# ScalarE's order inside a pipelined attention loop: the copy of one half tile's outputs placed ahead of the next half tile's exponential

## The chip, the cores and the metric

The kernel runs on one core of one Trainium2 chip. The metric is the time on the device of one execution, in microseconds (us). The engines are TensorE (PE in the profile; PEld is its weight load), VectorE (DVE), ScalarE (ACT), GpSimd (POOL) and SyncE (SP). Each works through its own program strictly in order, and they hand work over with semaphores.

## The reference

A batch of 64 sequences of 64 rows of 256 numbers goes through two pairs of layers: `x = x + attention1(experts1(x))`, then `x = x + experts2(attention2(x))`. The change is in attention2, whose work is pipelined with the routing of experts2:

```
# attention2: 16 heads of 64, one key and one value head for all, one extra "null" key
xn = layernorm(x, g_in);  q = (xn @ Wq) * 64**-0.5;  k, v = split(xn @ Wkv)
k, v = concat(null_k, k), concat(null_v, v)
sim  = q @ k.T + concat(null_bias, attn_bias)        # causal and padding mask
attn = softmax(sim, axis=-1)                          # 64 queries x 65 keys
out  = layernorm((attn @ v) @ Wo, g_out)
# experts2: route each row to 8 of 64 experts, plus a shared expert
routed = sum over the 8 chosen experts of weight * (relu(out @ up)**2 @ down)
return routed + relu(out @ shared_up)**2 @ shared_down
```

## The kernel before

The kernel is written engine by engine, with an order laid out by hand and semaphores with constant counts. After experts1 and attention1 come attention2 with its routing, and then the pass over the routed rows (`slot_experts`), which starts only when attention2's block of code has ended on all engines.

attention2 cuts the 4096 rows into 32 tiles of 128 rows (two sequences). A tile's 16 heads are worked in two halves, so there are `M` = 64 half tiles, numbered `m`. Eight half tiles make a block: `b = m // 8`, and `i = m % 8` is called the position here. Each engine runs one loop over `m`, and in turn `m` it does a fixed set of steps for the half tiles around `m`, then extra work that depends on the position. The extra work is, for block `b+1`, its queries, keys and values, and for the blocks before, the routing of their rows ("ages" counted in turns since the block ended) and the sending of routed rows to `x_slots`. When the half tiles are done, 19 more turns finish the routing.

The chain of one half tile, with the lines that the rows show:

- PE `scores(m)` (L1143), which waits until VectorE has read the scores of half tile m-1.
- DVE `shift(m)`: add the bias (L1567), row maxima (L1572), subtract them (L1573).
- ACT `exponential(m)` (L1338), in place, signals `e_ready`.
- DVE `row_sums(m)`: sum (L1578) and reciprocal (L1579). It waits for `e_ready`.
- POOL `normalize(m)` (L1092).
- PE `transpose_p(m)` (L1153): the probabilities, transposed into a bank of PSUM.
- ACT `transposed(m)` (L1343): copies them out.
- PE `outputs(m)` (L1162): probabilities times values, into PSUM bank 0.
- ACT `output(m)` (L1349): copies bank 0 out to `oT`, adding the null value as a bias.
- For each second half tile, PE `project(n)` (L1173), which waits for `output(2n+1)`, and DVE `projected(n)` (L1587 to L1589).

In turn `m`, PE issues `transpose_p(m)`, `outputs(m-1)`, `scores(m+2)`, then extra work, and in even turns `project(m/2 - 1)`. DVE does `shift(m+1)`, in odd turns `projected`, then `row_sums(m+1)`, then routing. ACT does `transposed(m)`, `exponential(m+1)`, `output(m-1)`, then extra work. POOL does `normalize(m+1)`, in odd turns the next bias and mask (L1084), then up to four sends (L1103).

Extra work in PE's two spare banks of PSUM is opened, filled and freed in a fixed order. PE's queries (L1213), for example, wait at position 7 until DVE has copied the ranks out (L1672), and at position 3 until ACT has copied features out (L1412). L1402 is a square root on ACT at position 1. The exponential that follows it needs another table of functions, so the program has an ACT_TABLE_LOAD ahead of it.

Of the kernel before, what the change touches and what calls it, by code (L numbers as in the profile page):

```python
# [92 lines left out]
def wait(eng, sem, value):  # L93

    if not (isinstance(value, int) and value <= 0):
        eng.wait_ge(sem, value)
# [17 lines left out]
def build(nc, x, xT, condT, cond, bias2, mask, w1gate, w1up, w1down, wtT, wgT,  # L114
# [3 lines left out]
    with ctx:  # L118
# [732 lines left out]
        def attention2(ph, flat):  # L851
# [135 lines left out]
            M = NB * HB  # L987
# [23 lines left out]
            def routed(m):  # L1011
                return [(r, m - HB * (r + 1)) for r in (m // HB - 1, m // HB - 2, m // HB - 3) if 0 <= r < NB]
# [317 lines left out]
            def scalar_program(act):  # L1330
# [5 lines left out]
                def exponential(m):  # L1336
                    act.wait_ge(s_sh, m + 1)
                    act.activation(sc[:, m % 2], sc[:, m % 2], ACT.Exp).then_inc(e_ready, 1)  # L1338

                def transposed(m):  # L1340
                    act.wait_ge(pT_ps, m + 1)
                    wait(act, o_ps, m - 1)
                    act.copy(pT[:, m % 2].rearrange("p j q -> p (j q)"), ps[:, 6 + m % 2, :]).then_inc(pT_sb, 1)  # L1343

                def output(m):
                    g = m % 2
                    act.wait_ge(o_ps, m + 1)
                    wait(act, yo_ps, m // 2)
                    act.activation(oT[:, 4 * g:4 * g + 4, :].rearrange("p j q -> p (j q)"), ps[:, 0, :], ACT.Identity,  # L1349
                                   bias=vnull[:, 0:1]).then_inc(oT_sb, 1)  # L1350

                def normalized(b, u):
                    if not 1 <= b < NB:
                        return
                    act.wait_ge(dev_known, 1 if b < 5 else 2)
                    if ("X", b - 1, u) in place:
                        bank, count = place["X", b - 1, u]
                        act.wait_ge(filled[bank], count)
                    for a in range(2):
                        n = b * TPB + 2 * u + a  # L1360
                        act.activation(xb[:, 2 * u + a, :], acc[:, n, :], ACT.Identity, bias=negm[:, n:n + 1]
                                       ).then_inc(centred, 1)
                    act.wait_ge(centred, 4 * (b - 1) + 2 * u + 2)
                    for a in range(2):
                        n = b * TPB + 2 * u + a
                        last = act.activation(xb[:, 2 * u + a, :], xb[:, 2 * u + a, :], ACT.Copy, scale=rstd[:, n:n + 1])
                    last.then_inc(xb_half, 1)

                def features(b, u):
                    if not present(("X", b, u)):  # L1370
                        return
                    src, done = source(("X", b, u))
                    for c in range(C):
                        last = act.activation(xT_[:, c, u * 2 * P:(u + 1) * 2 * P], src[:, c * 2 * P:(c + 1) * 2 * P],
                                              ACT.Copy, scale=gin[:, c:c + 1])
                    last.then_inc(done, 1)

                def keys_values(b, u):
                    if not present(("KV", b, u)):
                        return  # L1380
                    src, done = source(("KV", b, u))
                    act.copy(k[:, 4 * u:4 * u + 4, 0:S], src[:, 0:2 * P].rearrange("p (s k) -> p s k", s=4))
                    for s in range(2):
                        for h in range(2):
                            last = act.copy(
                                v[h * S:(h + 1) * S, 4 * u:4 * u + 4, :].rearrange("p (t s) d -> p t s d", s=2)[:, :, s, :],
                                src[s * S:(s + 1) * S, 2 * P:2 * P + 2 * DH2].rearrange("p (t d) -> p t d", t=2))
                    last.then_inc(done, 1)

                def queries(b, u, jj):  # L1390
                    if not present(("Q", b, u, jj)):
                        return
                    src, done = source(("Q", b, u, jj))
                    act.activation(q[:, 2 * jj:2 * jj + 2, u * 2 * P:(u + 1) * 2 * P],
                                   src.rearrange("p (j t) -> p j t", j=2), ACT.Copy, scale=DH2 ** -0.5).then_inc(done, 1)
# [36 lines left out]
                def route(r, age):  # L1432
                    if age == 1:
                        root(r)
                    elif age == 2:
                        scale_z(r)
                    elif age == 3:
                        z_features_0(r)
                    elif age == 4:
                        exp_logits(r)  # L1440
                        square(r, 0)
                    elif age == 5:
                        square(r, 1)
                    elif age == 6:
                        square(r, 2)
                        square(r, 3)
                        stage_z(r, 0)
                    elif age in (8, 10, 12):
                        stage_z(r, age // 2 - 3)

                exponential(0)
                for m in range(END):
                    b, i = m // HB, m % HB
                    if m < M:
                        transposed(m)
                    if m + 1 < M:
                        exponential(m + 1)
                    if 0 < m <= M:
                        output(m - 1)
                    if i == 0:  # L1460
                        queries(b, 1, 2)
                        keys_values(b, 1)
                        normalized(b + 1, 0)
                    elif i == 1:
                        queries(b, 1, 3)
                        features(b + 1, 0)
                    elif i == 2:
                        queries(b + 1, 0, 0)
                    for r, age in routed(m):
                        route(r, age)  # L1470
                    if i == 3:
                        queries(b + 1, 0, 1)
                    elif i == 5:
                        queries(b + 1, 0, 2)
                        queries(b + 1, 0, 3)
                        keys_values(b + 1, 0)
                        normalized(b + 1, 1)
                    elif i == 6:
                        features(b + 1, 1)
                    elif i == 7:  # L1480
                        queries(b + 1, 1, 0)
                        queries(b + 1, 1, 1)
# [78 lines left out]
            def vector_program(dve):  # L1561
# [207 lines left out]
                for m in range(END):  # L1769
# [12 lines left out]
                    for r, age in routed(m):  # L1782
                        route(r, age, st)
                dve.tensor_copy(be_i[:], be[:]).then_inc(tables, 1)
            return Later(load, pool_constants, causal_bias, act_constants, dve_constants, mask_terms, normalized,
                         ITEMS, on_act, item_pe, item_act, item_dve), (
                sync_program, gpsimd_program, tensor_program, scalar_program, vector_program)


# [356 lines left out]
```

## Time and profile before

| | us |
|---|---|
| median of 3 runs (lowest to highest) | 1897.56 (1889.48 to 1899.99) |
| the profiled execution's own time | 1893.21 |
| its span in the trace | 1891.5 |
| attention2's 64 half tiles, within the span | from 690.4 to about 1282 |
| the rest of routing and sending | about 1282 to 1392 |
| `slot_experts` | about 1392 to the end |

The last three numbers of Rows 1 are the clock that TensorE was granted as a share of its full 2.4 GHz, the busy share of the DMA engines and GB/s. The span is the time between the first and the last record of the trace. Starts in the rows below are counted from the span's start. A row of the timeline has the start, the duration, the engine, the line, what is written and read with its shape, and how many instructions were merged in it. In brackets at its end stands how long the engine had been idle ahead of it, and what ended that idle time.

### The profile page before, as it was taken

The page shows a single profiled execution, that of the slowest core. Times are in us where ns is not written, and L with a number is a line of the kernel's source. Part 1 is how long each engine was busy: PE and PEld are TensorE (multiplying, and loading weights), DVE is VectorE, ACT ScalarE, POOL GpSimd, SP SyncE. Part 2 cuts the span into 40 slices and gives each one's busy share as a digit, 9 for nine tenths or more (in the row PEclk, how much of TensorE's full clock was granted, in tenths as well). Part 3 has the DMA queues.
Part 4 walks back from the last instruction along what each step waited for, and adds up shares of the span by engine and source line. Part 5 has one row for each costly group of instructions (what it writes and reads, how often), then busy time and mean ns, then how long its engine had stood idle before and what let it go on. Part 6 is the DMA issues. An engine that isn't in the chain of part 4 may idle for free. (4 is left out here: it accounts for less than half of the span.)

```text
span 1891.5 us, 35725 instructions
## 1 busy us (share of the span) xinstructions
PE 1550.3 (82%) x12092; PEld 1240.9 (66%) x12093; DVE 1238.2 (65%) x3320; ACT 823.9 (44%) x1581; POOL 1000.3 (53%) x869
## 2 busy tenths in 40 slices
PE   5699999988888869989999898984229888888881
PEld 2588888854665547777777776763128877777770
DVE  2667777746767655688878888795414446666665
ACT  2233333324444334555555555543116555555550
POOL 1233333336665532226565665667617776776772
PEclk9899999999998989999999999997659999999996
DMA  4268347012000000001111111118656668898975
GB/s 150 65 185 239 113 129 232 1 31 56 24 24 13 13 23 2 1 1 60 55 54 55 52 58 57 54 63 279 166 188 181 191 211 266 285 284 263 282 221 167
DMA packets 153421, 226.61 MB, mean 120 GB/s; under 512 B 28617, under 2 KB 127568, under 8 KB 152661
## 3 DMA queue, kind: packets, MB, share of 16 engines
q1 hardware_dynamic: 111828, 119.82, 21.8%
q0 software_dynamic: 27648, 67.44, 10.4%
q10 hardware_dynamic: 13824, 37.75, 6.3%
q8 instruction: 75, 1.23, 0.3%
q14 instruction: 46, 0.37, 0.1%
HBM read 110.57 MB, written 122.75 MB: 123 GB/s over the span
## 5 line engine op out<-in xcount | busy, mean ns | idle before, releaser
L1913 POOL DMA_INDIRECT y_rows<-se_ys,se_yidx x320 | 323.2, 1010 | 156.7 <-issue 96.1
L1103 POOL DMA_INDIRECT x_slots<-wide,a_sidx x256 | 251.1, 981 | 77.1 <-issue 69.8
L441 POOL TENSOR_TENSOR e_hl<-e_h,e_hh 128x512 fp32r<-128x512 f32 x80 | 103.6, 1294 | 228.9 <-ACT e_hh L425 228.9
L1092 POOL TENSOR_TENSOR flat<-flat,a_rs 128x512 f32<-128x512 f32 x64 | 67.4, 1053 | 234.3 <-DVE a_rs L1579 234.3
L1956 PE MATMUL ps<-wide,se_hT 128*128 x640 | 159.0, 392 | 25.4 <-DVE se_ys L2044 25.1
L1944 PE MATMUL ps<-se_xsT,se_up 128*128 128x128 f32 x1280 | 163.2, 282 | 5.9 <-DVE se_hT L2033 4.9
L1933 PE MATMUL ps<-ident,se_xs 128*128 128x128 f32 x640 | 88.4, 283 | 92.9 <-DMA se_xs<-x_slots 75.7
L1944 PEld LDWEIGHTS ps<-se_xsT,se_up 128*128 128x128 f32 x1280 | 152.4, 195 | 14.1 <-issue 9.9
L1975 ACT COPY se_up<-w_up 128x256 f32 x320 | 105.8, 402 | 102.6 <-DMA se_be_row<-block_expert 51.3
L1933 PEld LDWEIGHTS ps<-ident,se_xs 128*128 128x128 f32 x640 | 74.6, 146 | 113.6 <-issue 65.0
L1956 PEld LDWEIGHTS ps<-wide,se_hT 128*128 128x128 f32 x640 | 117.7, 194 | 45.0 <-issue 31.7
L373 PE MATMUL ps<-xh,wh 128*128 128x512 f32 x320 | 126.7, 396 | 15.1 <-PEq L188 15.1
L460 DVE SCALAR_TENSOR_TENSOR acc<-ps,e_cexp,acc 128x256 f32<-128x256 f32 x320 | 132.2, 475 | 1.0 <-PE ps L375 0.6
L1989 ACT ACTIVATE se_ys<-ps,se_tail 128x256 f32<-128x256 f32 x160 | 67.2, 471 | 137.1 <-DMA y_rows<-se_ys,se_yidx 130.1
L1213 PE MATMUL ps<-w_up 128*128 128x256 f32 x448 | 113.7, 401 | 15.7 <-DVE flat L1672 8.8
L374 PE MATMUL ps<-xl,wh 128*128 128x512 f32 x320 | 126.4, 395 | 0.0
L375 PE MATMUL ps<-xh,wl 128*128 128x512 f32 x320 | 125.4, 392 | 0.0
L1173 PE MATMUL ps<-w_up,flat 128*128 128x256 f32 x512 | 119.5, 387 | 6.8 <-ACT flat L1349 6.8
L468 DVE TENSOR_TENSOR e_r<-ps,e_r 128x512 f32<-128x512 f32 x80 | 55.3, 691 | 98.5 <-ACT e_r L422 98.5
L1173 PEld LDWEIGHTS ps<-w_up,flat 128*128 128x128 f32 x512 | 98.0, 194 | 28.9 <-ACT flat L1349 9.5
L578 POOL TENSOR_TENSOR flat<-flat,a_mx 128x1024 f32<-128x1024 f32 x32 | 60.9, 1902 | 93.2 <-DVE a_mx L800 93.2
L2033 DVE SCALAR_TENSOR_TENSOR se_hT<-ps,se_hT 128x512 f32<-128x512 f32 x80 | 55.3, 691 | 82.3 <-ACT se_hT L1983 82.2
(277 smaller groups left out, 3809.7 us busy)
## 6 DMA issues: line engine op xcount, KB each, us to landing
x_slots<-wide SPq DMA_DIRECT2D x40, 1032.0 KB, 13.4
se_xs<-x_slots SPq DMA_DIRECT2D x80, 516.0 KB
se_got<-y_rows ACTq DMA_DIRECT2D x64, 512.0 KB, 4.7
y_rows<-se_ys,se_yidx POOLq DMA_INDIRECT x320
wide<-in_down SPq DMA_DIRECT2D x1, 4352.0 KB, 13.9
wide<-in_xT SPq DMA_DIRECT2D x2, 2048.0 KB, 10.5
flat<-in_x SPq DMA_DIRECT2D x8, 512.0 KB, 3.8
x_slots<-wide,a_sidx POOLq DMA_INDIRECT x256, 2.8
```

Of the source, the lines that this page charges most:

```text
L373: pe.matmul(out, h0, h1, start=start, stop=False)
L374: pe.matmul(out, h0, l1, start=False, stop=False)
L375: return pe.matmul(out, l0, h1, start=False, stop=stop)
L460: last = dve.scalar_tensor_tensor(acc[:, tile, :], y_bank(n, t), cexp[:, w, tile:tile + 1], acc[:, tile, :], ALU.mult, ALU.add)
L1103: pool.indirect_dma_start(out=x_slots, out_offset=bass.IndirectOffsetOnAxis(ap=sidx[:, t, k_:k_ + 1], axis=0), in_=stage[:, t, k_, :], in_ ...
L1173: last = pe.matmul(ps[:, 1, 0:D], oT[:, j, :], wo[:, j, :], start=(j == 0), stop=(j == J2 - 1))
L1213: last = pe.matmul(bank[:, a * 2 * P:(a + 1) * 2 * P], wq[:, c, (2 * jj + a) * P:(2 * jj + a + 1) * P], xT_[:, c, u * 2 * P:(u + 1) * 2 * ...
L1913: pool.indirect_dma_start(out=y_rows, out_offset=bass.IndirectOffsetOnAxis(ap=yidx[:, w % 2, b:b + 1], axis=0), in_=ys[:, w % 2, b, :], in ...
L1933: last = pe.transpose(ps[:, b // 2, (b % 2 * C + c) * P:(b % 2 * C + c + 1) * P], xs[:, w % XR, b, c * P:(c + 1) * P], ident[:])
L1944: last = pe.matmul(ps[:, 2, b * P:(b + 1) * P], up[:, (w - 1) % 2, b, c, :], xsT[:, (w - 1) % 2, b, c, :], start=(c == 0), stop=(c == C - 1))
L1956: last = pe.matmul(ps[:, 4 + b // 2, (b % 2) * D:(b % 2 + 1) * D], hT[:, w % 2, b, :], w_dn[:, bass.ds(e[b], 1), :].rearrange("p o n -> p ...
L1975: last = act.copy(up[:, w % 2, b], w_up[:, bass.ds(e[b], 1)].rearrange("p o c m -> p (o c) m"))
```

## The change

In ScalarE's loop, `output(m - 1)` is issued ahead of `exponential(m + 1)` instead of behind it. Nothing else is changed: no instruction is added or removed, and all waits stay with their instructions.

```
                     if m < M:
                         transposed(m)
+                    if 0 < m <= M:
+                        output(m - 1)
                     if m + 1 < M:
                         exponential(m + 1)
-                    if 0 < m <= M:
-                        output(m - 1)
                     if i == 0:
```

The first place is ScalarE's program at position 7 of a block (the transposed copy L1343, the exponential L1338, the output copy L1349, and behind them two copies of queries). Before:

```order
L1374 ACTIVATE w_up<-ps,a_gin 128x256 x2
L1343 COPY flat<-ps 128x512
L1338 ACTIVATE flat<-flat 128x520
L1349 ACTIVATE flat<-ps,a_vnull 128x512
L1394 ACTIVATE w_up<-ps 128x2x256 x2
```

and with the change:

```order
L1374 ACTIVATE w_up<-ps,a_gin 128x256 x2
L1343 COPY flat<-ps 128x512
L1349 ACTIVATE flat<-ps,a_vnull 128x512
L1338 ACTIVATE flat<-flat 128x520
L1394 ACTIVATE w_up<-ps 128x2x256 x2
```

L1349 and L1338 have changed places; the same happens in each turn from the second on. The second place is ScalarE's program at positions 2 and 3, behind the square root of L1402. Before:

```order
L1402 ACTIVATE a_sd<-a_sd 128x4
L1343 COPY flat<-ps 128x512
L1338 ACT_TABLE_LOAD
L1338 ACTIVATE flat<-flat 128x520
L1349 ACTIVATE flat<-ps,a_vnull 128x512
L1394 ACTIVATE w_up<-ps 128x2x256
L1407 ACTIVATE wide<-wide,a_sd 128x256 x4
L1429 COPY wide<-wide 128x8x256
L1343 COPY flat<-ps 128x512
L1338 ACTIVATE flat<-flat 128x520
L1349 ACTIVATE flat<-ps,a_vnull 128x512
L1412 COPY flat<-ps 128x512
```

and with the change:

```order
L1402 ACTIVATE a_sd<-a_sd 128x4
L1343 COPY flat<-ps 128x512
L1349 ACTIVATE flat<-ps,a_vnull 128x512
L1338 ACT_TABLE_LOAD
L1338 ACTIVATE flat<-flat 128x520
L1394 ACTIVATE w_up<-ps 128x2x256
L1407 ACTIVATE wide<-wide,a_sd 128x256 x4
L1429 COPY wide<-wide 128x8x256
L1343 COPY flat<-ps 128x512
L1349 ACTIVATE flat<-ps,a_vnull 128x512
L1338 ACTIVATE flat<-flat 128x520
L1412 COPY flat<-ps 128x512
```

Here the output copy now stands ahead of the table load too, and L1412 still follows the pair. The programs of the other four engines are the same in both kernels.

## Rows read from the trace of the kernel before

**Rows 1.** The half tiles' stage: busy us (instructions) of PE, PEld, DVE, ACT, POOL.

```profile
690.39:1282.00 591.61, 531.73 (x4543) 416.32 (x4544) 470.94 (x1455) 316.63 (x550) 314.68 (x277) 0.97 0.12 42
```

**Rows 2.** Waits from 690 to 1282: us in total, times, longest.

```profile
DVE a_rs L1578 <- ACT flat L1338: 65.1, 51, 6.1
...
PE ps L1213 <- DVE flat L1672: 8.8, 6, 1.5
...
PE ps L1213 <- ACT flat L1412: 6.9, 6, 1.5
...
PE ps L1173 <- ACT flat L1349: 6.8, 5, 1.8
```

**Rows 3.** Timeline at position 7 (end of turn 31, and turn 39).

```profile
969.36 1.35 PE L1213 MATMUL ps<-w_up 128*128 128x256 f32 x5 [1.47 <-DVE flat L1672]
...
1042.33 0.64 ACT L1338 ACTIVATE flat<-flat 128x520 f32<-128x520 f32 x1
...
1042.44 0.38 PE L1162 MATMUL ps<-flat,a_v 64*64 64x256 f32 x2
...
1042.87 0.69 ACT L1349 ACTIVATE flat<-ps,a_vnull 128x512 f32<-128x512 f32 x1
1043.07 0.69 DVE L1578 TENSOR_REDUCE a_rs<-flat 128x8 f32<-128x520 f32 x1 [0.54 <-ACT flat L1338]
...
1048.42 0.92 PE L1213 MATMUL ps<-w_up 128*128 128x256 f32 x3 [1.46 <-DVE flat L1672]
```

**Rows 4.** Timeline at positions 1 and 2 (turns 41 and 42).

```profile
1060.50 0.43 DVE L1587 COPY wide<-ps 128x256 f32<-128x256 f32 x1 [2.38 <-PE ps L1173]
...
1061.88 0.59 ACT L1343 COPY flat<-ps 128x512 f32<-128x512 f32 x1
...
1062.36 0.64 ACT L1338 ACTIVATE flat<-flat 128x520 f32<-128x520 f32 x1
...
1063.03 0.69 DVE L1578 TENSOR_REDUCE a_rs<-flat 128x8 f32<-128x520 f32 x1 [1.35 <-ACT flat L1338]
...
1072.95 1.15 PE L1143 MATMUL ps<-w_up 64*64 64x65 f32 x32 [2.79 <-DVE flat L1567]
```

**Rows 5.** Timeline at positions 3 and 4 (turns 35 and 36).

```profile
1004.60 0.67 ACT L1349 ACTIVATE flat<-ps,a_vnull 128x512 f32<-128x512 f32 x1
...
1005.17 0.57 ACT L1412 COPY flat<-ps 128x512 f32<-128x512 f32 x1
...
1005.80 0.48 PE L1213 MATMUL ps<-w_up 128*128 128x256 f32 x1 [1.28 <-ACT flat L1412]
...
1015.14 0.30 PEld L1243 LDWEIGHTS ps<-flat,wide 128*128 128x128 f32 x2 [0.20 <-DVE acc L1667]
```

**Rows 6.** Timeline at the start of the loop (turns 1 and 4).

```profile
700.28 0.64 ACT L1338 ACTIVATE flat<-flat 128x520 f32<-128x520 f32 x1
...
701.71 0.69 ACT L1349 ACTIVATE flat<-ps,a_vnull 128x512 f32<-128x512 f32 x1 [0.79 <-PE ps L1162]
...
718.85 0.48 PE L1173 MATMUL ps<-w_up,flat 128*128 128x256 f32 x1 [1.84 <-ACT flat L1349]
```

**Rows 7.** Timeline of the last block (turns 57, 61, 62) and behind it.

```profile
1220.22 0.70 DVE L1578 TENSOR_REDUCE a_rs<-flat 128x8 f32<-128x520 f32 x1 [0.41 <-ACT flat L1338]
...
1257.79 0.64 ACT L1338 ACTIVATE flat<-flat 128x520 f32<-128x520 f32 x1
...
1258.68 0.69 DVE L1578 TENSOR_REDUCE a_rs<-flat 128x8 f32<-128x520 f32 x1
...
1269.44 1.01 POOL L1103 DMA_INDIRECT x_slots<-wide,a_sidx  x1 [0.16 <-issue]
```

**Rows 8.** Timeline of ScalarE at changes of table (turns 41, 42).

```profile
1065.68 1.28 ACT L1402 ACT_TABLE_LOAD   x1
1066.97 0.20 ACT L1402 ACTIVATE a_sd<-a_sd 128x4 f32<-128x4 f32 x1
...
1074.30 0.64 ACT L1338 ACTIVATE flat<-flat 128x520 f32<-128x520 f32 x1 [3.23 <-DVE flat L1573]
```

More of the change, by code:

```diff
@@ L1455, in scalar_program @@
                         transposed(m)
+                    if 0 < m <= M:
+                        output(m - 1)
                     if m + 1 < M:
                         exponential(m + 1)
-                    if 0 < m <= M:
-                        output(m - 1)
                     if i == 0:
```

## The prediction

> **What bounds the kernel now.** I read the busy times by stage first. In the stage of the half tiles TensorE is busy for 531.7 of 591.6 us, VectorE for 470.9, ScalarE for 316.6 [rows 1]. ScalarE has room, so the change cannot pay by its own busy time. It can only move the moments at which others are released. TensorE and VectorE are both nearly full, and each waits for the other at some points.
>
> The totals of waits come next. VectorE waited for the exponential 51 times, 65.1 us in all; these waits are the ones that the change touches for the worse. TensorE waited for the output copy (L1349) 5 times, 6.8 us, and 6 times, 6.9 us, for L1412, a copy that is queued behind the pair. These are the ones it touches for the better. TensorE also waited 6 times, 8.8 us, for VectorE's copy of the ranks (L1672) [rows 2].
>
> Totals do not say whether a wait matters, so I followed the timeline through a whole block. The same wait of TensorE comes at 969.36 and at 1048.42, a block of 79.06 us [rows 3], and the steps between stand alike in the blocks from 2 on, which makes a walk possible. The path that sets the pace runs as follows. At position 7, exponential, row sums, VectorE's routing, L1672, TensorE's queries, which waited 1.46 us for it [rows 3]. TensorE then runs on until VectorE's L1587, which waits 2.38 us for it, and position 1: exponential, row sums, 9 us of routing without a gap, and L1567, for which TensorE waited 2.79 us [rows 4]. From there VectorE leads through positions 2 to 4, until TensorE's L1243, which starts when VectorE is done with L1667 [rows 5], and TensorE leads back to position 7. The exponential is therefore on the path twice in a block, and the output copy is not.
>
> **The spacings.** ScalarE starts the next instruction 0.48 us after L1343 starts (1061.88 to 1062.36) [rows 4], 0.54 after the exponential (1042.33 to 1042.87) [rows 3], and 0.57 after the output copy (1004.60 to 1005.17) [rows 5]. VectorE's row sums start 0.03 after the exponential's end (1062.36 + 0.64 = 1063.00, start 1063.03) [rows 4]. The output copy cannot start before TensorE's outputs have ended. At position 7 they end at 1042.44 + 0.38 = 1042.82, and the copy started at 1042.87 although the exponential had been ahead of it [rows 3].
>
> **The change, place by place.**
>
> Position 7. The copy starts at 1042.87 as before, since TensorE holds it there. The exponential follows at 1043.44 instead of 1042.33, which is 1.11 later. It ends at 1044.08, so row sums start at 1044.11 instead of 1043.07: 1.04 later. (VectorE already started 0.10 after the exponential's end, which is why it is not 1.11.) The chain behind it has no gap up to TensorE's wait. There are six such waits [rows 2]: 6 x 1.04 = **6.2 us**.
>
> Position 0. The exponential is again held behind the outputs, about 1.1 us beyond what position 7 has passed on. VectorE's wait of 2.38 us for TensorE at L1587 follows [rows 4] and covers it: 0. Without that cover it would be another 1.1 in each block.
>
> Position 1. Here ScalarE comes late to L1343, and the outputs are done by the time the copy may start, at 1062.36. The exponential then starts at 1062.93, 0.57 later. VectorE was waiting for it (1.35 us) [rows 4]. Five blocks: 5 x 0.57 = **2.9 us**; the last block is taken apart below.
>
> Positions 2 to 4. The exponential waits for VectorE's L1573 itself, as at 1074.30 with 3.23 us idle [rows 8]. The output copy now runs in that idle time and delays nothing. At position 3, L1412 takes the place of L1349 and starts 0.57 earlier, and so do the queries that waited 1.28 us for it. But the next meeting point is L1243, which waits for VectorE [rows 5], and VectorE is no earlier. I book 0. If it were kept, it would be 6 x 0.57 = 3.4 us of gain.
>
> Positions 5 and 6. The exponential is 1.11 and 0.6 later. VectorE is late with its next steps, but at position 6 ScalarE's own extra work holds the exponential in any case, and at position 7 TensorE's outputs do. I book 0.
>
> The start of the loop. There is no routing yet, and the half tile's own chain sets the pace. In turn 1 the exponential moves from 700.28 to 701.71 + 0.57 = 702.28, 2.0 later [rows 6]. I expect a second loss of about 1.1 two turns on. Against these, the output copy is no longer behind a late exponential at turn 4, where TensorE waited 1.84 us for it [rows 6]. That leaves 2.0 + 1.1 - 1.84 = 1.3, and the next wait of this kind can give back more; the five together are 6.8 [rows 2], so a further one is (6.8 - 1.84) / 4 = 1.2 on the mean. Between 0.1 and 1.3 I take **0.7 us**.
>
> The last block has less other work. In turn 57 the outputs hold the copy as at position 7, and VectorE waited 0.41 us for the exponential [rows 7], so all 1.11 us pass. In turn 61 the exponential moves from 1257.79 to 1258.90 and ends at 1259.54, so row sums move from 1258.68 to 1259.57 [rows 7]: 0.89. Nothing covers either, as VectorE goes on from here to the last row sums without waiting for TensorE: 1.11 + 0.89 = **2.0 us**. TensorE's waits for the output copy in this block vanish (three of the five), but TensorE does not lead here, so they give nothing. Behind the last half tile GpSimd issues sends one behind another (36 of them) from 1269.44 on [rows 7], so the rest starts later by the whole sum, and nothing in it gives that back.
>
> The sum is 6.2 + 2.9 + 0.7 + 2.0 = **11.8 us**. Against the profiled execution's 1893.21 that gives 1905.0. The median of the three runs shown is 4.35 higher, and on it the sum gives 1909.4. I forecast 1909.
>
> **The table load.** At position 2 the load of the exponential's table now stands behind the output copy, and so starts about 0.57 to 1.1 us later. The row shows that a load takes 1.28 us and the next instruction starts at its end: 1065.68 + 1.28 = 1066.96, next start 1066.97 [rows 8]. The exponential had 3.23 us to spare behind the load, so nothing is passed on. The Trainium skill ("ScalarE: Activation LUTs", What ACT_TABLE_LOAD costs) puts a switch of tables at 1.28 us for the load and some 1.38 more for a drain. This trace shows no drain behind the load. By that rule 3.23 us would still cover a block's load, and the sum would stay 11.8; only if the one load at the routing's start (turn 10) lay open would it be an estimated 13.2.
>
> **The rivals.**
>
> *Absorbed.* VectorE and TensorE have more play than my walk shows, and only the six ranks waits, or less, come through: 6.2 us, down to 2 with the gain of 3.4 at position 3 kept. For it: 65.1 us of waits are spread over 51 places, and most lie off the path. Against it: the chains at positions 7 and 1 have no gap in the rows. With 6.2 it gives 1904, with 2 it gives 1900.
>
> *Faster.* TensorE is the fullest engine, and its waits for the output copy (6.8 us) go away, with 3.4 us of the waits for L1412. If TensorE alone set the pace, all of 10.2 us would be won: 1887. It decides from the point at which the later exponential is covered at positions 7 and 1, that is, if VectorE had over 1.0 us to spare there. The rows show VectorE waiting for the exponential at both, and TensorE for VectorE.
>
> *At every half tile.* If VectorE set the pace everywhere, each of 62 exponentials would pass on at least 0.57 us: 35 us, 1933. Against it stand VectorE's waits for TensorE, as 2.38 at L1587, and the exponentials that wait for VectorE.
>
> **How the numbers follow.** My walk gets 0.60. Its own range is 7 to 17.5 us. The lower end has 0.57 at all eleven places (6.3), nothing at the start and 0.9 at the end; the upper end has 1.11 at all eleven (12.2), 3.1 at the start, where nothing is given back, and 2.2 at the end. Absorbed gets 0.27, every half tile 0.08, faster 0.05. A measurement of this kernel can tell about 0.5%, 9.5 us, from no change. The walk lies above this by little, so about a tenth of it falls within. That gives slower 0.62, same 0.33, faster 0.05. The range goes from 1900, well into "absorbed", to 1917, which is the walk's upper end with 2 us for the spread of the runs.
>
> **What the new profile would show.** At position 7, L1349 starts 0.05 after the outputs end, and the exponential 0.57 later; VectorE waits about 1.0 longer for it; TensorE's wait for L1672 grows by 1.0. TensorE's wait for L1567 at position 2 grows from 2.79 by some 0.6. The block's period grows from 79.06 to 80.7 us. TensorE's waits for the output copy are gone or nearly so. TensorE's wait for L1412 falls by 0.57 and reappears in front of L1243. The last row sums and GpSimd's first send behind them are 11 to 12 us later, and `slot_experts` takes as long as before. The forecast is wrong if the period grows by under 1 us (a cover that I missed) or by over 3 (position 0 or 5 on the path too).

## The result: slower, by more than the sum of the moved waits

The changed kernel takes 1917.35 us (median of 10 runs, 1912.26 to 1921.76), the kernel before 1897.15 (10 runs, 1889.48 to 1901.94). The ratio is 1.0109, 95% interval 1.0091 to 1.0126. The forecast of 1909 had the direction. The time lies 0.35 us above the end of its range, and the loss is 20.2 us where the sum was 11.8.

The profiled execution took 1918.33 us, its span is 1916.6. Measured from the first to the last row sums (L1578) of the stage, the half tiles took 576.17 us before and 597.99 after, 21.8 more. From there to `slot_experts` it is 124.6 and 125.5 us, and `slot_experts` itself 499.6 and 501.5. So the loss lies in the stage that the change touches. Further down, "the stage" is always this stretch from first to last row sums, read in one profiled execution.

The busy times of the longer stage after, in the columns of [rows 1]:

```profile
690.39:1304.00 613.61, 541.48 (x4546) 422.34 (x4547) 472.71 (x1458) 320.67 (x550) 314.11 (x277) 0.96 0.12 40
```

No engine has new instructions (the counts agree within the few records that are missing), but TensorE is busy for 541.5 us instead of 531.7. Waits alone would not make an engine busier. The waits of the same stage after, in the columns of [rows 2]:

```profile
DVE a_rs L1578 <- ACT flat L1338: 98.6, 58, 5.5
...
PE ps L1143 <- DVE flat L1567: 25.6, 10, 3.9
...
PE ps L1213 <- DVE flat L1672: 15.4, 6, 2.6
...
PE ps L1243 <- DVE acc L1667: 4.2, 6, 1.0
...
PE ps L1213 <- ACT flat L1412: 3.9, 6, 0.9
...
PE ps L1173 <- ACT flat L1349: 1.6, 3, 0.8
```

The wait for the ranks (L1672) went from 8.8 to 15.4 us over the same six places. That is 6 x 1.10, as forecast. The waits for L1349 and L1412 fell from 6.8 and 6.9 to 1.6 and 3.9, also as forecast. What TensorE does behind the wait is the surprise. Here is the timeline of the changed kernel at position 7 of turn 39, which answers to [rows 3]:

```profile
1051.80 0.38 PE L1162 MATMUL ps<-flat,a_v 64*64 64x256 f32 x2
...
1052.23 0.69 ACT L1349 ACTIVATE flat<-ps,a_vnull 128x512 f32<-128x512 f32 x1 [0.44 <-PE ps L1162]
...
1052.82 0.62 ACT L1338 ACTIVATE flat<-flat 128x520 f32<-128x520 f32 x1
...
1053.54 0.69 DVE L1578 TENSOR_REDUCE a_rs<-flat 128x8 f32<-128x520 f32 x1 [1.07 <-ACT flat L1338]
...
1058.87 3.21 PE L1213 MATMUL ps<-w_up 128*128 128x256 f32 x8 [2.56 <-DVE flat L1672]
...
1061.88 1.06 PE L1153 MATMUL ps<-ident,flat 128*128 128x128 f32 x4
```

And the same place one block earlier, in turn 31 of the same execution:

```profile
978.15 1.99 PE L1213 MATMUL ps<-w_up 128*128 128x256 f32 x8 [2.57 <-DVE flat L1672]
...
979.98 0.60 PE L1153 MATMUL ps<-ident,flat 128*128 128x128 f32 x4
```

The wait is the same, 2.56 and 2.57 us. Behind it the same eight matmuls take 3.21 us in one block and 1.99 in the other, and the four transposes 1.06 and 0.60. The granted clock tells the two apart. The columns are those of [rows 1]; the first two rows are of the kernel after (turns 39 and 31), the third is of the kernel before:

```profile
1060.00:1062.00 2.00, 2.00 (x6) 1.45 (x6) 0.98 (x2) 0.00 (x0) 1.55 (x2) 0.50 0.23 83
```

```profile
978.00:982.00 4.00, 3.85 (x53) 3.11 (x53) 2.19 (x4) 1.44 (x3) 3.09 (x4) 1.00 0.26 96
```

```profile
1048.00:1052.00 4.00, 3.58 (x46) 2.91 (x50) 2.46 (x4) 1.55 (x4) 3.09 (x4) 1.00 0.20 73
```

Where the eight matmuls took 3.21 us, TensorE had 0.50 of its clock, the 1.2 GHz level; in the other two places it had all of it. The clock fell behind the ranks wait in five of the changed kernel's six blocks and in none of the six before. Each fall delays everything behind it by about 1.6 us (1.5 to 1.7 in the shifts of the row sums), so five cost 8.0. The Trainium skill ("TensorE: Matmul & The Clock Gate", HAM oscillation) describes a loop in which TensorE waits for a DMA between its bursts of matmuls, is throttled again in each wait and starts the next burst at the lower clock. Its waits are longer than the 2.57 us here; the five blocks show the same picture, and turn 31 does not.

The kernel before has such falls too, at another place. At position 2, behind TensorE's wait of 2.79 to 2.81 us for L1567, the clock was at its lower level in five of six blocks. In turn 34 the same eight matmuls took 3.23 us there:

```profile
993.89 1.08 PE L1143 MATMUL ps<-w_up 64*64 64x65 f32 x32 [2.79 <-DVE flat L1567]
994.90 3.23 PE L1213 MATMUL ps<-w_up 128*128 128x256 f32 x8
```

These falls cost nothing. In turn 50 the clock stayed up and the same matmuls took 1.99 us, yet that block was as long as the others (79.07 us from ranks wait to ranks wait, against 79.06). VectorE leads at positions 2 to 4, and TensorE waits for it or for ScalarE soon after in any case. At position 7 it is TensorE that leads to the next meeting point, so there a fall costs its full length. The added waits at position 7 are nearly as long as those at position 2, so the trace before held both the warning and the price.

Added up by place, in shifts of the row sums against the kernel before: start of the loop up to and with turn 17 1.1, position 7's waits 6.6, five clock falls there 8.0, position 1 in the four blocks after that 2.3, turn 57 1.1, turn 61 2.6. That is 21.7 beside the measured 21.8.

### The profile page after: what moved, and what is told of

The parts are those of the page before. It is cut to its first block and busy times, and to the rows that moved or that the text cites. A ratio compares the mean times of both kernels' runs of the same rounds, so it can differ in the third digit from the quotient of the medians.

```text
span 1916.6 us, 35725 instructions
## 1 busy us (share of the span) xinstructions
PE 1563.2 (82%) x12092; PEld 1252.1 (65%) x12093; DVE 1238.0 (65%) x3320; ACT 827.5 (43%) x1581; POOL 998.3 (52%) x869
## 3 DMA queue, kind: packets, MB, share of 16 engines
q1 hardware_dynamic: 111828, 119.82, 21.7%
## 5 line engine op out<-in xcount | busy, mean ns | idle before, releaser
L1944 PE MATMUL ps<-se_xsT,se_up 128*128 128x128 f32 x1280 | 168.3, 287 | 5.5 <-DVE se_hT L2033 4.4
L1944 PEld LDWEIGHTS ps<-se_xsT,se_up 128*128 128x128 f32 x1280 | 157.6, 201 | 13.3 <-issue 9.5
L1213 PE MATMUL ps<-w_up 128*128 128x256 f32 x448 | 122.2, 424 | 19.3 <-DVE flat L1672 15.4
L375 PE MATMUL ps<-xh,wl 128*128 128x512 f32 x320 | 125.5, 392 | 0.0
L1213 PEld LDWEIGHTS ps<-w_up 128*128 128x128 f32 x448 | 90.1, 209 | 39.9 <-DVE flat L1672 17.8
```

The source lines that it names most:

```text
L375: return pe.matmul(out, l0, h1, start=False, stop=stop)
L1213: last = pe.matmul(bank[:, a * 2 * P:(a + 1) * 2 * P], wq[:, c, (2 * jj + a) * P:(2 * jj + a + 1) * P], xT_[:, c, u * 2 * P:(u + 1) * 2 * ...
L1944: last = pe.matmul(ps[:, 2, b * P:(b + 1) * P], up[:, (w - 1) % 2, b, c, :], xsT[:, (w - 1) % 2, b, c, :], start=(c == 0), stop=(c == C - 1))
```

## The experiments

Ratios are to the kernel before, run on the same chip. The stage is compared with 576.17 us before. "Falls" are the blocks of six in which position 7's matmuls behind the ranks wait ran at the lower clock.

| kernel | median us (runs) | ratio, 95% interval | stage against before | falls |
|---|---|---|---|---|
| change at position 7 only | 1912.81 (5) | 1.0088, 1.0067 to 1.0109 | +16.35 | 6 |
| change everywhere but at 7 | 1903.18 (11) | 1.0044, 1.0022 to 1.0066 | +7.08 | 0 |
| before's order, late exponential at 7 | 1916.63 (5) | 1.0107, 1.0074 to 1.0139 | +17.34 | 6 |
| change, 9 transposes in the wait | 1913.89 (5) | 1.0095, 1.0074 to 1.0116 | +13.96 | 0 |
| before, 9 transposes in the wait | 1896.58 (11) | 1.0003, 0.9989 to 1.0017 | +0.12 | 0 |
| change, 15 transposes in the wait | 1915.77 (5) | 1.0092, 1.006 to 1.0124 | +14.87 | 0 |
| change, once more | 1916.99 (6) | 1.012, 1.0091 to 1.0149 | +20.0 | 4 |
| change, transposes in the waits of position 7 and turn 60 | 1912.09 (6) | 1.0092, 1.0069 to 1.0116 | +15.7 | 0 |
| position 7 only, 15 transposes | 1905.72 (6) | 1.0064, 1.0039 to 1.0089 | +6.77 | 0 |
| change where no exponential is held | 1899.91 (12) | 1.001, 0.9992 to 1.0028 | +1.04 | 0 |
| each copy where it hurts least | 1892.37 (12) | 0.9969, 0.9951 to 0.9986 | -7.38 | 0 |

### Position 7 alone, and all but position 7

```
                     if m < M:
                         transposed(m)
+                    if i == 7 and 0 < m <= M:       # the other kernel: i != 7
+                        output(m - 1)
                     if m + 1 < M:
                         exponential(m + 1)
-                    if 0 < m <= M:
+                    if i != 7 and 0 < m <= M:       # the other kernel: i == 7
                         output(m - 1)
```

> The order of the change only in turns at position 7; all other turns as before. Theory A (the late exponential makes TensorE wait 2.57 us for the ranks, and the clock granted behind that wait is the lower level, so each position 7 costs 1.1 + 1.6 us): about 6 x 1.1 + 5 x 1.6 = 14.6 us above before, ratio 1.007 to 1.009, with the clock at its lower level behind most of these waits. Rival B (the cost is spread over all positions, as the output copy stands in front of every exponential): about a sixth of the change's 20 us, ratio 1.001 to 1.003.

> The order of the change in all turns but those at position 7. Theory A: 5 x 0.57 (position 1) + 0.5 (start) + 1.1 + 2.6 (last block, where the trace of the change showed a clock fall too) = 7 us above before, ratio 1.002 to 1.005, TensorE's waits for the ranks still 1.46. Rival B: five sixths or more of the 20 us, ratio about 1.009.

The trace of the first is 16.35 us longer, of the second 7.08. Position 7 has most of the loss, and far more than the 6.2 us booked for it. The two together (23.4) are near the whole (21.8), so no large part depends on both. In the first kernel, at turn 39:

```profile
1060.46 2.83 PE L1213 MATMUL ps<-w_up 128*128 128x256 f32 x8 [2.57 <-DVE flat L1678]
...
1063.09 1.06 PE L1153 MATMUL ps<-ident,flat 128*128 128x128 f32 x4
```

It has the wait of 2.57 and the slow matmuls, in six blocks of six: 6 x (1.11 + 1.6) = 16.3 of the +16.35. The second kernel keeps a wait of 1.52 us there and has no fall at position 7. Its total agrees with the 7 us expected, but not its parts: of the 2.6 us expected at turn 61 only 0.96 came, and 0.5 and 0.7 came at turns 27 and 43, behind falls at position 2.

### The late exponential without the change

Rival: not the lateness but the order itself does it, for instance through when PSUM bank 0 is read. So here the order is that of before, and only the exponential of position 7 is late, because ScalarE makes its copy L1343 three times in place of once.

```
                 def transposed(m):
                     ...
+                    for n_ in range(2 if m % HB == 7 else 0):
+                        act.copy(pT[:, m % 2].rearrange("p j q -> p (j q)"), ps[:, 6 + m % 2, :]).then_inc(again, 1)
+                        act.wait_ge(again, 2 * (m // HB) + n_ + 1)
                     ...
```

> The order of before in all turns; at position 7 ScalarE makes its copy of the transposed probabilities (L1343) three times over, each behind the end of the one before, so that the exponential behind it is some 1.2 us later and the output copy is not earlier but later too. Theory A (only the lateness of the exponential at position 7 counts): the same loss as from the swap at position 7 alone, 6 x (1.2 + up to 1.6) = 14 to 16 us, ratio 1.007 to 1.009. Rival (the early output copy does harm in itself): well below, at most 6 x 0.5 = 3 us, ratio 1.002.

The stage is 17.34 us longer, a little more than the 14 to 16 expected; each block adds about 1.24 for the lateness and 1.6 for the fall. At turn 39, ScalarE, then TensorE:

```profile
1050.94 1.21 ACT L1345 COPY flat<-ps 128x512 f32<-128x512 f32 x2
1052.18 0.59 ACT L1347 COPY flat<-ps 128x512 f32<-128x512 f32 x1
1052.66 0.64 ACT L1339 ACTIVATE flat<-flat 128x520 f32<-128x520 f32 x1
1053.20 0.68 ACT L1353 ACTIVATE flat<-ps,a_vnull 128x512 f32<-128x512 f32 x1
```

```profile
1058.74 3.21 PE L1214 MATMUL ps<-w_up 128*128 128x256 f32 x8 [2.69 <-DVE flat L1676]
1061.75 1.06 PE L1154 MATMUL ps<-ident,flat 128*128 128x128 f32 x4
```

The exponential (L1339 here) stands ahead of the output copy, and the result at position 7 is the changed kernel's: the wait, 3.21 and 1.06. So the early output copy is not needed for the loss. An exponential that comes about 1.2 us late is enough.

### Filling the wait

If the clock falls because TensorE stands idle, idle work in the wait should keep it up while the wait's end stays where it is. In these kernels TensorE transposes the identity into a spare part of a free bank, just ahead of the second group of queries at position 7. The results of these transposes are not used.

```
                     queries(b + 1, 1, 0)
+                    if 1 <= b < NB - 1:
+                        for _ in range(9):          # 15 in the other kernel
+                            pe.transpose(ps[:, 6 + (m + 1) % 2, 0:P], ident[:], ident[:])
                     queries(b + 1, 1, 1)
```

On the changed kernel with 9, on the kernel before with 9, on the changed kernel with 15:

> The change in all turns, and nine extra transposes of the identity matrix on TensorE (results read by nobody) between the two queries of position 7 in blocks 1 to 6, inside the wait for the ranks, so that TensorE is busy for about 1.35 of the 2.57 us. Theory A: the granted clock stays at its upper level behind the wait, each position 7 costs 1.1 instead of 2.7, so 5 x 1.6 = 8 us are won back from the change: about 12 us above before, ratio 1.006. Rival (the slow queries are slow for another reason, such as traffic of DMAs or a bank of PSUM): still 2.7 us each, ratio 1.011.

> The kernel before with the same nine extra transposes. The wait there is 1.46 us, and behind it the clock was at its upper level anyway. Both theories: no difference from before, ratio 0.999 to 1.001. If the extra work itself costs or wins something, it shows here.

> The change in all turns, and fifteen extra transposes of the identity matrix (results read by nobody) instead of nine in the wait for the ranks at position 7, some 2.3 of the 2.57 us. With nine, the profiled execution had won back 7.9 us of the change's loss, but the median of the timed runs only 2.7. Theory A (the clock falls behind the long wait): with the wait nearly filled the clock stays up in nearly every execution, so all runs are at about +12 us, ratio 1.006, and their spread shrinks. Rival (the win with nine transposes was chance): ratio 1.009 to 1.011 as with the change.

On the kernel before they change nothing: 1.0003 and +0.12 us. On the changed kernel no fall is left at position 7, and the stage is 7.9 and 6.9 us shorter than the changed kernel's. That the first is just the 8 us expected is in part luck: turn 60, which these kernels do not fill, also kept its clock (1.7 us won), and at position 2 of turns 18, 42 and 50 the clock was low for longer than in the kernel before, which cost 0.65, 0.35 and 0.75 us.

The timings missed. The ratios are 1.0095 and 1.0092 where the theory of the clock had 1.006 for both; that is nearer to the rivals, 1.011 and 1.009 to 1.011. The medians are 1913.89 and 1915.77 against 1917.35, so 3.5 and 1.6 us of the 7 to 8 show, and the intervals are too wide to tell more. A trace is one execution, and other parts of the program vary: in the second trace the stage begins 4.6 us later than before's (first row sums at 695.6 instead of 691.1), with a mean granted clock of 0.91 instead of 0.94 from 600 to 691 us, and from the last row sums to the end it takes 630 us instead of 624.

### The change again, position 7 and turn 60 filled, and position 7 filled alone

The start of the loop muddies those timings, so three kernels were timed together: the changed kernel as it is; one with 15 transposes at position 7 and 6 + 6 in turn 60, where the clock also fell; and position 7 alone with 15, which leaves the start untouched.

```
+                    if m == M - 4:                  # ahead of scores(m + 2), and again ahead of shared_up(b - 1, 0)
+                        for _ in range(6):
+                            pe.transpose(ps[:, 6 + (m + 1) % 2, 0:P], ident[:], ident[:])
```

> The changed kernel once more, on the same chip and beside the same runs of before as the two kernels with transposes in the wait, since those are to be compared with it. Both theories: ratio 1.009 to 1.012; the stage of the half tiles (first to last row sums) 21 to 23 us longer than the 576.2 of before, if the clock falls in it as it did in the first trace.

> The change with fifteen transposes in the wait at position 7 and twelve more in turn 60, ahead of the scores and ahead of the first product of the shared expert, where the trace of the change had the clock at its lower level right behind two short waits. Theory A: the five clock falls at position 7 and the one in turn 60 go, 8 + 1.7 us: the stage is 12 us longer than before instead of 22, which is what the walk of the prediction gave; ratio 1.006. Rival (the slower queries are not the clock's doing): stage 20 or more, ratio 1.010. The pass over the routed rows varied from 497 to 505 us in the traces so far, so the stage decides, not the whole time.

> The order of the change only at position 7, with fifteen transposes in the wait there. Without them its stage was 16.35 us longer than before. Theory A: 6 x 1.1 = 6.7 us remain, ratio 1.0035. Rival: 15 us or more remain, ratio 1.008.

The third gives the cleanest answer. At turn 39:

```profile
1050.50 1.80 PE L1316 MATMUL ps<-ident 128*128 128x128 f32 x15
...
1053.25 1.99 PE L1213 MATMUL ps<-w_up 128*128 128x256 f32 x8 [0.95 <-DVE flat L1681]
...
1055.08 0.60 PE L1153 MATMUL ps<-ident,flat 128*128 128x128 f32 x4
```

The transposes take 1.80 us of the wait, 0.95 stay idle, and the eight matmuls are back at 1.99 us. VectorE is exactly as late as in the same kernel without the transposes; only the clock differs. The stage is +6.77 instead of +16.35, which is 6 x 1.11 = 6.7: the prediction's term, once the clock is kept up. The timings are weaker again. The median is 1905.72 instead of 1912.81, on another chip. The ratios, 1.0064 and 1.0088, differ by 4.6 us of about 1897, but their intervals overlap, and 1.0064 lies between the theory's 1.0035 and the rival's 1.008, with the theory's just outside the interval. So the cause is shown in the stage of the traces; how much of it a median execution wins back is not.

The changed kernel again has falls in four blocks instead of five, and 2.7 us at the start instead of 1.1: which blocks fall differs from run to run. The kernel with position 7 and turn 60 filled is at 1912.09, 4.9 us under the changed kernel beside it, and its stage 4.3 shorter. I expected a ratio of 1.006 and +12 for the stage, and got 1.0092 and +15.7. Position 7 and position 1 run as the sum had them (about 1.1 and 0.57 in each block), as does turn 61 (0.95). But 4.1 us instead of 1.1 come from the start, where the mean granted clock from 690 to 714 us was 0.59 instead of 0.72, and 0.6 from a fall at position 2 of turn 34. Nothing that I ran controls the start. Nor do the transposes in turn 60 show anything: that turn kept its clock without them in three other traces of the change (the repeated run and both kernels filled at position 7 only).

### The copies placed where nothing is held

Two kernels ask whether any place gains. The first has the output copy ahead of the exponential only at positions 2, 3 and 4 (3 from block 2 on) and at position 6 of the last block. The second adds the opposite move: where the exponential was ready before the transposed copy started, it goes ahead of that copy too.

```
+                    out_first = i in (2, 4) or (b >= 2 and i == 3) or (b == 7 and i == 6)
+                    exp_first = (i in (0, 1, 7) or (i == 6 and b < 7) or (b == 0 and i in (3, 5)) or (b == 1 and i == 5))   # False in the first
+                    if exp_first and m + 1 < M:
+                        exponential(m + 1)
                     if m < M:
                         transposed(m)
+                    if out_first and 0 < m <= M:
+                        output(m - 1)
-                    if m + 1 < M:
+                    if not exp_first and m + 1 < M:
                         exponential(m + 1)
-                    if 0 < m <= M:
+                    if not out_first and 0 < m <= M:
                         output(m - 1)
```

> The output copy ahead of the exponential only where the exponential waited for VectorE before (positions 2 and 4, position 3 from block 2 on, position 6 in the last block). By the walk: nothing is delayed; 1.5 us are won at the start (TensorE's wait of 1.84 us in turn 4), position 3's 0.57 us vanish in front of L1243: 0 to 2 us below before, ratio 0.999 to 1.000. If the change's early output copy had a use of its own, as the rival 'faster' has it, up to 8 us, ratio 0.996.

> As the run with the output copy first in the safe places, and the exponential even ahead of the transposed copy (L1343) where it was ready before that copy started (positions 7, 0, 1, 6 of the blocks before the last, 7, 0, 1 of the last, and some turns of blocks 0 and 1). By theory A row sums come 0.5 us earlier at positions 7 and 1, each of which is on the path: 6 x 0.5 + 6 x 0.48 + 2 at the start = 8 us below before, ratio 0.996. Rival (the exponential is on the path only when it is late, and something else is just behind it): no gain, ratio 0.999 to 1.001.

The first is no different from before (1.001, +1.04). It won 1.5 us at turns 4 and 5, where TensorE had waited for L1349, as expected, and lost 1.7 by turn 7, where the clock had fallen (0.50 from 738 to 740 us, where the kernel before had 1.00); 0.8 more went at turn 43. So nothing was left of the removed waits in this execution, though the prediction's sum had booked a gain of 1.84 us for the first of them.

The second beats both kernels: 1892.37, ratio 0.9969 (0.9951 to 0.9986), stage -7.38 us where 8 were expected. Its timeline at turn 39:

```profile
1040.36 0.63 ACT L1338 ACTIVATE flat<-flat 128x520 f32<-128x520 f32 x1
...
1040.88 0.58 ACT L1343 COPY flat<-ps 128x512 f32<-128x512 f32 x1
...
1041.14 0.69 DVE L1584 TENSOR_REDUCE a_rs<-flat 128x8 f32<-128x520 f32 x1
...
1041.59 0.69 ACT L1349 ACTIVATE flat<-ps,a_vnull 128x512 f32<-128x512 f32 x1
...
1046.49 1.99 PE L1213 MATMUL ps<-w_up 128*128 128x256 f32 x8 [0.82 <-DVE flat L1678]
```

VectorE no longer waits for the exponential there, and TensorE waits 0.82 us for the ranks instead of 1.46. The order of the three ScalarE instructions is worth real time, but in the direction opposite to the change.

## Why the prediction was right in direction and short in size

**The wait at position 7: right.** L1349 started 0.05 us behind the outputs, at 1052.23 against 1051.80 + 0.38 = 1052.18, the exponential 0.59 after it, and TensorE's wait grew from 1.46 to 2.56: 1.10 where the sum had 1.04. One mark missed: VectorE's own wait for the exponential grew only from 0.54 to 1.07, since VectorE had itself come 0.57 later out of position 6. The lateness that reached TensorE was the full one.

**The size of position 7: wrong, and this is the step that failed.** The sum took 1.04 us per block as the price of a longer wait and held TensorE's work behind it at its old durations. The term was 6.2 us and measured 6.6 + 8.0 = 14.6. The 8.0 are five falls of the clock, which the sum put at nothing without a reason, though the trace before shows five of them at position 2. The kernel with position 7 alone filled shows the cause: with the same lateness and 0.95 us of TensorE's wait left idle instead of 2.57, position 7 costs 6 x 1.13. The delayed exponential shows that the order is not needed for it. Turn 61 has the same addition. There the sum had 0.89 and 2.6 were lost. With both at their booked size, the time would have lain inside the range. The matmuls L1243 of turn 60, after and before, behind waits of the same length:

```profile
1271.15 3.65 PE L1243 MATMUL ps<-flat,wide 128*128 128x512 f32 x4 [1.03 <-DVE acc L1667]
```

```profile
1251.39 1.98 PE L1243 MATMUL ps<-flat,wide 128*128 128x512 f32 x4 [1.03 <-DVE acc L1667]
```

**Position 0: right.** Its later exponential was covered by L1587, whose wait went from 2.38 to 1.31 us, 1.07 less. **Position 1: right.** The exponential started 1.07 after L1343 instead of 0.48, VectorE's wait grew from 1.35 to 1.92, 0.57, and TensorE's for L1567 from 2.79 to 3.38. The sum counted it five times; at turn 17 nothing more than 0.06 us came through. These rows of the kernel after answer to [rows 4]:

```profile
1072.59 0.42 DVE L1587 COPY wide<-ps 128x256 f32<-128x256 f32 x1 [1.31 <-PE ps L1173]
...
1073.96 0.58 ACT L1343 COPY flat<-ps 128x512 f32<-128x512 f32 x1
...
1074.45 0.69 ACT L1349 ACTIVATE flat<-ps,a_vnull 128x512 f32<-128x512 f32 x1
1075.03 0.64 ACT L1338 ACTIVATE flat<-flat 128x520 f32<-128x520 f32 x1
1075.70 0.69 DVE L1578 TENSOR_REDUCE a_rs<-flat 128x8 f32<-128x520 f32 x1 [1.92 <-ACT flat L1338]
...
1085.63 0.69 PE L1143 MATMUL ps<-w_up 64*64 64x65 f32 x32 [3.38 <-DVE flat L1567]
...
1086.98 0.64 ACT L1338 ACTIVATE flat<-flat 128x520 f32<-128x520 f32 x1 [2.70 <-DVE flat L1573]
```

**Positions 2 to 4: right.** TensorE's waits for L1412 fell by 3.0 us over six places, at turn 43 from 1.47 to 0.63, and came back ahead of L1243. There TensorE's matmul waited 0.64 us where it had not waited before; only its weight load had, 0.20 [rows 5]:

```profile
1096.96 1.99 PE L1213 MATMUL ps<-w_up 128*128 128x256 f32 x8 [0.63 <-ACT flat L1412]
...
1106.89 0.70 PE L1243 MATMUL ps<-flat,wide 128*128 128x512 f32 x1 [0.64 <-DVE acc L1667]
```

**The period** was to go from 79.06 to 80.7 us. From the transposed copy of turn 31 to that of turn 39 (970.47 to 1051.21), a block with no fall at its position 7, it was 80.74. From turn 39 to turn 47 (1051.21 to 1133.59), with one, it was 82.38, 3.3 over before. The bound of 3 us that I had set for "wrong" was passed, though not for the reason that I had named beside it, position 0 or 5 on the path.

**The start of the loop: open.** With turn 17 it was booked at 0.7 + 0.57 = 1.3 and took 1.1 in one trace of the change and 2.7 in the other. That the first agrees is luck as much as insight, since the clock at the start moves it by more than its size. **The table load: right.** The exponential at position 2 had 2.70 us to spare (the last row above under position 1), so the later load passed nothing on. The load of the routing's start in the changed kernel has no drain behind it, 764.08 + 1.28 = 765.36:

```profile
764.08 1.28 ACT L1338 ACT_TABLE_LOAD   x1
765.37 0.64 ACT L1338 ACTIVATE flat<-flat 128x520 f32<-128x520 f32 x1
```

So the drain that the Trainium skill ("ScalarE: Activation LUTs", What ACT_TABLE_LOAD costs) adds to a load does not show in this trace either, and the estimate of 13.2 falls with it. The later stages passed the loss on in full, as forecast: GpSimd's first send behind the last row sums came 22.4 us later than in [rows 7].

```profile
1291.82 1.01 POOL L1103 DMA_INDIRECT x_slots<-wide,a_sidx  x1 [0.16 <-issue]
```

**The rivals.** Absorbed fell with the waits at positions 7 and 1, which came through whole. Faster fell too: TensorE's waits for the output copy were nearly gone and the time went up, and the kernel with copies ahead only where nothing is held won nothing. At every half tile would have been 35 us; the row sums shift only at the start, at positions 7 and 1 and in the last block.

**What stays open.** Turn 31 kept its clock behind a wait of 2.57 us, the repeated run kept it in two blocks of six, and turn 60 lost it behind a wait of 1.03 that had cost nothing before. The length of the wait alone does not decide a single block. I can say what such falls cost and that filling the wait removes them, not which block will have one. Why the start's low stretch differs between traces is open as well, and with it some 1.5 to 3 us in each comparison of stages. And the timed medians give back only 1.6 to 4.9 us where position 7 is filled; whether that is falls elsewhere or the rest of the program is not shown.

## What to carry to other kernels

When an edit lengthens a wait of TensorE inside a dense loop, add to the wait the price of the clock: read in the trace how long the work behind the wait takes at each of the two levels, and let the range reach to a fall at every such place (here 1.04 against 2.7 us per block). Ask also who leads behind the wait: the same fall cost nothing at position 2, where VectorE led. A copy that nobody waits for must not stand ahead of an exponential that VectorE waits for, and TensorE behind it, least of all when the copy is itself held by a third engine; the fuller engine's removed waits are worth nothing if it waits for the same partner later. The order is worth trying position by position, since the same three instructions won 0.3% when the exponential went first where others waited for it.

## What the hardware showed that I had not expected

- In the kernel before, a wait of TensorE of 2.79 to 2.81 us at position 2 was followed by the lower clock in five of six blocks, and the block without a fall was no shorter (79.07 against 79.06 us).
- A wait of TensorE 1.1 us longer (1.46 to 2.57) was followed by the lower clock in 21 of 24 places at position 7 (changed kernel 5 and 4 of 6, position 7 alone 6, delayed exponential 6), and by none of 6 in the kernel before.
- One such fall cost about 1.6 us: eight 128x256 matmuls took 3.21 us instead of 1.99, and four 128x128 transposes 1.06 instead of 0.60.
- With nine or with fifteen transposes of the identity in the wait (fifteen took 1.80 us), the matmuls behind it ran at the full clock in all six blocks, in four kernels. In the kernel before nine of them cost nothing (ratio 1.0003).
